# Four graph layers on one core: three of five weight splits in the second layer's projections, and the short tile's update behind the low halves

### What is the reference?

```python
# layer 0
a_norm = dis[:, None] * adj * dis[None, :];  h = (a_norm @ x) @ W.T + b
# layer 1
s = (x @ W_Q) @ (x @ W_K).T * adj / sqrt(512);  h = softmax(s) @ (x @ W_V)
# layer 2
s = q @ k.T / sqrt(512) + adj + adj;            h = softmax(s) @ (x @ Wv.T + bv)
# layer 3
h = relu((dinv * (adj + I) * dinv @ x + x) @ W + b)
```

### What was edited?

In layer 0 only M1 and V1 are split. M2, V2 and V3 are loaded when layer 0 has ended, reduced by DVE in layer 1's projections (steps 7 to 9 of 22), scaled at step 12, and split and stored at steps 13 to 16 and after. The space comes from pT, `blocks` and `columns`; so the x tiles that layer 0 hands to layer 1 arrive in two slots of qT, where it was five of `blocks`. Transfers that overwrite `columns`, and the first use of pT, wait for the three stores. In both attention layers, DVE's `update` of the short tile (tile 0) is moved in the step of tile 1 from chunk 0 to chunk 2, behind `split_lo_of` of the second half; only a copy of its accumulator (`take_parts`) and, in layer 1, the count of nonzeros stay at chunk 0. `normalise` and `flip_x` of it move by one chunk.

```diff
-UNITS = 5
+UNITS = 2
+LATE_LARGEST, LATE_SCALE, LATE_SPLIT = 7, 12, 13
+        late_whole = [pT_whole[:, 0:KD * D], pT_whole[:, PT_HALF:PT_HALF + KD * D], blocks_flat[:, 0:KD * D]]
+        late_halves = [columns_halves, late_whole[0].bitcast(F16).rearrange("p (h n) -> p h n", h=2), columns_halves]
-            return X_RING // 2 if l == 1 else X_RING
+            return 2 if l == 1 else X_RING
-        UNIT_ORDER = (M1, M2, V1, V2, V3)
+        UNIT_ORDER = (M1, V1)
+        LATE = (M2, V2, V3)
+            def late_load(i):
+                if i < 2:
+                    sp.wait_ge(used, TILES - 1 + i)
+                    sp.wait_ge(kept[i], 16 * TILES // 2)
+                    sp.dma_start(late_whole[i], parked_dram[PARKED[LATE[i]]]).then_inc(late_in[i], 16)
+                    return
+                sp.dma_start(late_whole[i]..., w3...).then_inc(late_in[i], 16)
+            def late_store(i):
+                sp.wait_ge(late_lo, i + 1)
+                sp.dma_start(split_dram[STORED[LATE[i]]]..., late_halves[i]).then_inc(late_stored[i], 16)
...
                     fetch_turned(1, TILES - 1)
+                    for i in (2, 0, 1):
+                        late_load(i)
+                    for i in range(3):
+                        late_store(i)
...
+            def late_high(i):
+                act.wait_ge(late_scaled, 1)
+                if i == 1:
+                    act.wait_ge(late_lo, 1)
+                if i == 2:
+                    act.wait_ge(late_stored[0], 16)
+                which = LATE[i]
+                nc.scalar.activation(late_halves[i][:, 0, :], late_whole[i], ACT.Copy, scale=...).then_inc(late_hi, 1)
...
+                        if l == 1 and LATE_SPLIT <= t < LATE_SPLIT + 3:      # ACT, projections
+                            late_high(t - LATE_SPLIT)
...
+                        if l == 1 and LATE_LARGEST <= t < LATE_LARGEST + 3:  # DVE, projections
+                            late_largest(t - LATE_LARGEST)
+                        if l == 1 and t == LATE_SCALE:
+                            late_scales()
+                        if l == 1 and LATE_SPLIT < t <= LATE_SPLIT + 3:
+                            late_low(t - LATE_SPLIT - 1)
...
+                            second = isinstance(t, int) and t == 1
+                            if c == 0 and second:
+                                take_parts()
+                                if l == 1:
+                                    nonzero(2, 0)
+                            elif c == 0 and not first:
-                            if c == 0 and not first:
                                 update(t - 1, 1 - s)
...
                                 chunk_max(t + 1, 1 - s, c - 1)
...
+                            if second and c == 2:
+                                update(0, 0)
                             if not first:
-                                if c == 3:
+                                if c == (4 if second else 3):
                                     normalise(t - 1, 1 - s)
-                                if c == 4:
+                                if c == (5 if second else 4):
                                     flip_x(t - 1, 1 - s)
```

More of the change, by code:

```diff
@@ L193, in graph_layers @@
         parts = sb("parts", [P, 2])
+        late_max = sb("late_max", [P, 3])
+        late_bound = sb("late_bound", [P, 3])
         short_top = sb("short_top", [P, 1])
@@ L208, in graph_layers @@
         X_FIRST = (5, 5, 10)
+        PT_HALF = BLOCKS * P // 2
+        columns_halves = columns_flat[:, 0:KD * D].bitcast(F16).rearrange("p (h n) -> p h n", h=2)
+        late_whole = [pT_whole[:, 0:KD * D], pT_whole[:, PT_HALF:PT_HALF + KD * D], blocks_flat[:, 0:KD * D]]
+        late_halves = [columns_halves, late_whole[0].bitcast(F16).rearrange("p (h n) -> p h n", h=2), columns_halves]
         def x_group(g):
@@ L222, in x_ring @@
         def x_ring(l):
-            return X_RING // 2 if l == 1 else X_RING
+            return 2 if l == 1 else X_RING
         def x_arrival_slot(l, t):
             r, half = t % x_ring(l), X_RING // 2
+            if l == 1:
+                return qT[:, r, :, :, :].rearrange("p h k n -> p (h k n)").bitcast(F32)
             return (blocks_flat, columns_flat)[r // half][:, (r % half) * D:(r % half + 1) * D]
@@ L285, in graph_layers @@
         UNIT_SLOT = M1_SLOT
-        UNIT_ORDER = (M1, M2, V1, V2, V3)
+        UNIT_ORDER = (M1, V1)
+        LATE = (M2, V2, V3)
         PARKED = {M2: 0, V2: 1}
-        unit_halves = columns_flat[:, 0:KD * D].bitcast(F16).rearrange("p (h n) -> p h n", h=2)
-        first_halves = w16[:, :, :, :].rearrange("p h k n -> p h (k n)")
+        unit_halves = w16[:, :, :, :].rearrange("p h k n -> p h (k n)")
         bank = [ctx.enter_context(nc.psum_tensor(f"bank{i}", [P, 512], F32)) for i in range(8)]
@@ L328, in graph_layers @@
         unit_in = sem("unit_in")
+        late_in = [sem(f"late_in{i}") for i in range(3)]
+        late_set = sem("late_set")
+        late_all = sem("late_all")
+        late_scaled = sem("late_scaled")
+        late_hi = sem("late_hi")
+        late_lo = sem("late_lo")
+        late_stored = [sem(f"late_stored{i}") for i in range(3)]
         early_set = sem("early_set")
@@ L525, in unit_load @@
             def unit_load(u):
-                which = UNIT_ORDER[u]
                 sp.wait_ge(split_lo, u + 1)
                 sp.wait_ge(parked, 16 * len(PARKED))
[L530 to L534, removed]
+                sp.dma_start(slot3(UNIT_SLOT), wv1.rearrange("(k p) n -> p k n", p=P)).then_inc(unit_in, 16)
+            def late_load(i):
[4 more added lines that the diff above has]
+                    return
+                sp.dma_start(late_whole[i].rearrange("p (k n) -> p k n", k=KD), w3.rearrange("(k p) n -> p k n", p=P))\
+                    .then_inc(late_in[i], 16)
+            def late_store(i):
+                sp.wait_ge(late_lo, i + 1)
+                sp.dma_start(split_dram[STORED[LATE[i]]].rearrange("p (h n) -> p h n", h=2), late_halves[i]).then_inc(late_stored[i], 16)
             def unit_store(u):
@@ L571, in move @@
                     at_least(sp, half_lo[h], n)
+                    if l == 1 and isinstance(t, int) and t == 1:
+                        for stored in late_stored:
+                            sp.wait_ge(stored, 16)
                     if not isinstance(t, int):
@@ L762, in _ @@
                     load_x(l + 1, 1, 1)
+                if l == 0:
+                    pool.wait_ge(late_set, 1)
+                    nc.gpsimd.partition_all_reduce(late_bound[:, :], late_max[:, :], P, RMAX).then_inc(late_all, 1)
             for s in range(2):
@@ L1101, in _ @@
                     act.wait_ge(scales_set, 1)
-                    nc.scalar.activation(first_halves[:, 0, :], slot(W0T), ACT.Copy, scale=early_scale[:, 0:1]).then_inc(split_hi, 1)
+                    nc.scalar.activation(unit_halves[:, 0, :], slot(W0T), ACT.Copy, scale=early_scale[:, 0:1]).then_inc(split_hi, 1)
                 elif o < 3:
@@ L1112, in unit_hi @@
                     .then_inc(split_hi, 1)
+            def late_high(i):
[5 more added lines that the diff above has]
+                which = LATE[i]
+                nc.scalar.activation(late_halves[i][:, 0, :], late_whole[i], ACT.Copy, scale=scale[:, which:which + 1]).then_inc(late_hi, 1)
             def first_x_hi(t):
@@ L1141, in move_second_half @@
                     at_least(act, half_lo[1], inner(l, 1))
+                    for stored in late_stored:
+                        act.wait_ge(stored, 16)
                     for i in (2, 3):
@@ L1373, in _ @@
             dve.wait_ge(split_hi, 1)
-            nc.vector.scalar_tensor_tensor(first_halves[:, 1, :], slot(W0T), early_scale[:, 0:1], first_halves[:, 0, :],
+            nc.vector.scalar_tensor_tensor(unit_halves[:, 1, :], slot(W0T), early_scale[:, 0:1], unit_halves[:, 0, :],
                                            ALU.mult, ALU.subtract).then_inc(split_lo, 1)
@@ L1382, in unit_largest, with late_largest @@
                     dve.wait_ge(unit_in, 16 * u)
-                biggest = largest(which, slot(UNIT_SLOT))
-                if which == M2:
+                largest(which, slot(UNIT_SLOT)).then_inc(bounds_set, 1)
+            def late_largest(i):
+                dve.wait_ge(late_in[i], 16)
+                biggest = nc.vector.tensor_reduce(late_max[:, i:i + 1], late_whole[i], AX.X, ALU.max, apply_absolute_value=True)
+                if LATE[i] == M2:
                     step(biggest)
@@ L1387, in unit_largest, with late_scales, late_low @@
                     step(nc.vector.tensor_scalar(amax[:, 6:7], amax[:, 6:7], 2.0 ** -9, None, ALU.mult))
-                    biggest = nc.vector.tensor_tensor(amax[:, M2:M2 + 1], amax[:, M2:M2 + 1], amax[:, 6:7], ALU.max)
-                biggest.then_inc(bounds_set, 1)
+                    biggest = nc.vector.tensor_tensor(late_max[:, i:i + 1], late_max[:, i:i + 1], amax[:, 6:7], ALU.max)
+                if i == 2:
```

(26 more changed lines are left out.)

### What does the profiler show before the change?

The page is one execution under the profiler, slowest core; times in us unless marked ns, Lnnn a source line. Parts: engine busy times, 40 slices in busy tenths (PEclk is TensorE's granted clock), DMA queues, the critical chain, the costliest instruction groups (busy, mean ns, idle before and its releaser), DMA issues. The chain is left out here.

```text
span 2287.1 us, 33826 instructions
## 1 busy us (share of the span) xinstructions
PE 2238.6 (98%) x12843; PEld 1144.0 (50%) x12843; DVE 1407.3 (62%) x2667; ACT 555.1 (24%) x741; POOL 162.2 (7%) x292
## 2 busy tenths in 40 slices
PE   7989999999999999999999999999999999999998
PEld 4545555555545555555544544555555544444443
DVE  5886666654777676776675566666666667333332
ACT  3873333222222122112223221222122123200000
POOL 0001101110000000000000000000000000011110
PEclk8999999999999999999999999999999999999999
DMA  9747877860444444444442233444444336144342
GB/s 366 293 173 270 308 268 271 293 208 1 130 124 119 119 119 126 126 117 126 114 146 96 94 104 111 118 120 126 122 122 121 106 116 198 39 139 149 143 144 78
DMA packets 121699, 346.81 MB, mean 152 GB/s; under 512 B 22150, under 2 KB 55942, under 8 KB 103528
## 3 DMA queue, kind: packets, MB, share of 16 engines
q1 hardware_dynamic: 106552, 296.45, 40.3%
q0 software_dynamic: 14288, 47.66, 6.2%
q10 hardware_dynamic: 768, 1.44, 0.3%
HBM read 209.32 MB, written 78.49 MB: 126 GB/s over the span
## 5 line engine op out<-in xcount | busy, mean ns | idle before, releaser
L1011 PE MATMUL bank<-v,pT 128*128 128x512 f16 x5248 | 1160.0, 379 | 8.9 <-DVE pT L1506 8.5
L1011 PEld LDWEIGHTS bank<-v,pT 128*128 128x128 f16 x5248 | 511.3, 98 | 594.0 <-issue 12.8
L880 PE MATMUL bank<-xT,qT 128*128 128x512 f16 x3024 | 590.9, 354 | 0.0
L880 PEld LDWEIGHTS bank<-xT,qT 128*128 128x128 f16 x3024 | 279.5, 98 | 297.6 <-issue 2.4
L1154 ACT ACTIVATE pT<-columns 128x1408 f16<-128x1408 f32 x80 | 109.9, 1377 | 559.1 <-DMA columns<-blocks 559.1
L849 PE MATMUL bank<-w,xT 128*128 128x512 f16 x1056 | 231.4, 379 | 2.0 <-ACT v L1128 1.2
L1217 ACT ACTIVATE arow<-arow,negmax,const 128x2708 f32<-128x2708 f32 x42 | 111.0, 2644 | 363.5 <-DVE negmax L1657 192.2
L1436 DVE STREAM_TRANSPOSE blocks<-arow 128x2688 f32<-128x2688 f32 x40 | 119.1, 2978 | 120.6 <-ACT arow L1217 120.6
L849 PEld LDWEIGHTS bank<-w,xT 128*128 128x128 f16 x1056 | 102.5, 98 | 126.8 <-issue 5.8
L1639 DVE TENSOR_REDUCE cmax<-arow 128x1 f32<-128x512 f32 x252 | 151.5, 615 | 2.5
L1515 DVE SCALAR_TENSOR_TENSOR pT<-bank,ascale,pT 128x512 f16<-128x512 f32 x132 | 87.9, 678 | 93.0 <-ACT pT L1175 92.5
(11 more groups left out here) (225 smaller groups left out, 1374.5 us busy)
## 6 DMA issues: line engine op xcount, KB each, us to landing
arow<-in_adj SPq DMA_DIRECT2D x67, 1354.0 KB, 15.7
columns<-blocks SPq DMA_DIRECT2D x624, 88.0 KB, 2.1
turned_adjacency<-pT SPq DMA_DIRECT2D x22, 1376.0 KB, 6.1
pT<-turned_adjacency SPq DMA_DIRECT2D x22, 1376.0 KB, 5.8
x_rows<-xn POOLq DMA_DIRECT2D x66, 256.0 KB, 2.4
x_turned<-xt SPq DMA_DIRECT2D x264, 64.0 KB, 4.6
xr<-x_rows POOLq DMA_DIRECT2D x66, 256.0 KB, 3.1
blocks<-x_turned SPq DMA_DIRECT2D x46, 256.0 KB, 5.0
```

The costliest lines, as they stand in the source:

```text
L880: last = nc.tensor.matmul(b[:, 0:w], qT[:, s, qh, k, :], xT[:, xh, k, 512 * c:512 * c + w], start=(n == 0), stop=(n == 3 * KD - 1))
L1011: last = nc.tensor.matmul(out_bank[s][:, :], pT[:, s, ph * TILES + k, :], v16[:, k, vh, :], start=(k == 0 and ph + vh == 0), stop=(k == TI ...
```

### How long did it take before?

| what | value |
|---|---|
| time, median of 3 | 2291.08 us (2289.27 to 2291.81) |
| profiled execution: its time, its span | 2288.69 us, 2287.1 us |
| PE busy | 2238.6 us, 98% |
| DVE, ACT busy | 62%, 24% of the span |
| DVE, ACT busy from 500 to 560 us (layer 1's projections) | 24.67 us, 15.45 us |
| PE idle, released by DVE's low half of pT (L1506) | 8.5 us in 5 waits, longest 2.9 us |
| DVE reduction 128x512 fp32 (L1639), low half of v 128x512 (L1486) | 615 ns, 689 ns |
| ACT high half 128x1408 fp32 (L1154) | 1377 ns |
| short tile's update in layer 2, after its fold | 1302.20 to 1305.18 us |
| short tile's update in layer 1, after its fold | 593.26 to 595.59 us |
| layer 1, tile 2: second low half done; aggregation begins | 633.10 us; 635.07 us |

### What was predicted before the run?

PE was taken to bound the kernel, other engines counting only where PE waits. 2.0 (late weights) + 3.0 (layer 2) + 0.4 (layer 1) = 5.4 us, less 0.4: 2291.1 + 5.0 = 2296.1 us, between 2290 and 2301 us.

### Faster or slower?

About level: a run takes 0.27% more time than it did.

The changed kernel takes 2295.24 us (median of 14 runs, 2291.87 to 2300.01) beside 2289.74 us of the kernel before (14 runs, 2287.0 to 2292.5). The ratio is 1.0027 (6.2 us), 95% interval 1.0020 to 1.0034: slower by 4.6 to 7.8 us. The profiled executions have spans of 2292.1 us and 2287.1 us, 5.0 us apart.

A forecast was written before the change was run, and what follows sets the result against it.

The forecast's parts named there:

- the late weights: Layer 1's projections: alternating splits end one to five microseconds after PE wants the last banks for the first query, 2.0 us lost.
- a lighter layer 0: Layer 0: PE is busy without a gap, so removed work returns nothing, except 0.4 us for small gaps that may close.
- The main cause: Both attention layers: the moved update goes ahead of tile 2's row maximum; 3.0 us lost in layer 2, 0.4 in layer 1.
- Tile 1's low halves gain nothing: Layer 2, tile 1: DVE stood idle 2.78 us for ACT, which waited for the columns' moves, so the stall stays.
- Layer 2 was forecast to lose 3.0 us: Layer 2, tile 2: the update's 3.0 us go ahead of the row maximum, nothing in the chain is slack.
- Layer 1 was forecast to lose 0.4 us: Layer 1, tile 2: the update takes 2.3 us, the same chain has 2.0 us to spare, so 0.4 us is lost.
- The case for a faster kernel: Projections absorb late work, tile 2's earlier scores mostly offset the update, tile 1's stalls go: 2287 us; faster by over 0.2%: 0.08.

The follow-up runs named there:

- spare work behind: Kernel before plus two unused DVE reductions per attention layer in tile 1's step, behind the second low half: 2296.52 us, ratio 1.0028.
- spare work ahead: Kernel before plus the same two unused DVE reductions one chunk earlier, just ahead of the first low half: 2290.87 us, ratio 1.0011.

### Why was the prediction right?

The forecast was 2296 us, slower by 5.0 us: 3.4 us from the moved update, 2.0 us from the late weights, less 0.4 us for a lighter layer 0. Measured were 2295.24 us and a loss of 4.6 to 7.8 us. The main cause was the forecast one; the terms for the late weights and for layer 0 were not borne out. Taken step by step:

- **The main cause, as forecast.** The change moved the short tile's update, 2.3 us of DVE work in layer 1 and 3.0 us in layer 2, out of a stretch in which DVE waited for ACT, which itself waited for the moves of the columns, into one with little or no slack: behind tile 1's low halves and ahead of tile 2's row maximum. From there the delay goes through ACT's exponentials, DVE's turn, sixteen moves, and the split, to the aggregation for which PE waits: tile 2's aggregation began 1.18 us later behind tile 1's in layer 1, and 2.58 us later in layer 2. With the moved update alone the kernel took 2293.93 us, 1.0019 times the kernel before (4.3 us); with all the late weights and the update back in its place it took 2290.1 us, 1.0005 times, which can't be told from none. Two spare reductions of 3.04 us in the place of the moved update delayed tile 2 by 4.0 us over both layers; in the idle stretch they delayed the tiles by 0.7 us.
- **Tile 1's low halves gain nothing, as forecast.** PE's wait ahead of tile 1 was 1.41 us in layer 1 before and after, and 2.89 us before and 2.99 us after in layer 2, while DVE's own wait ahead of layer 2's first low half rose from 2.78 to 7.42 us. The wait that ends last there is ACT's for the moves.
- **Layer 2 was forecast to lose 3.0 us and lost 2.6 us.** The row maximum came the full 2.96 us later, but the moves up to the second high half took 0.38 us less. The 0.83 us for which PE already waited there before did show that the chain had no slack.
- **Layer 1 was forecast to lose 0.4 us and lost 1.2 us, and 2.2 us with the moved update alone.** The term was 2.3 us of work less 2.0 us of slack, and both were nearly right: the exponentials began 2.28 us later behind tile 1. What it left out is that the moves need not take the same time. From the first move's issue to the second high half it was 11.57 us before, 12.29 us after (0.72 us more) and 13.33 us with the moved update alone (1.76 us more). Delay and longer moves together, less what reached PE, leave 1.8 us of slack in both kernels, and in the one with the spare work behind the low halves. Why the moves landed later isn't shown.
- **The late weights were forecast to cost 2.0 us at layer 1's first query; this step failed.** PE has no gap there: 228 matmuls take 49.37 us before, after and with the late weights alone. The forecast let the last low half of v that the query needs end one to five microseconds too late; it ended about 0.8 us before the query. The alternation of the splits was as forecast (ACT waited 3.08 us for the first low half and 1.42 us for the first store), but a low half took DVE 2.34 us and not 2.7 us, and the chain as a whole was shorter than assumed.
- **A lighter layer 0 was to give back 0.4 us of small gaps; this failed too.** DVE fell by 9.4 us and ACT by 5.9 us in 100 us, and PE did 532 matmuls in both. From PE's last gap of layer 0, ahead of the splits that the change takes away, to the end of the layer the kernels took 275.77 us before and after. The forecast itself had PE without a gap there, and that part was right.
- **The case for a faster kernel, 2287 us, was half right.** It let the projections absorb all the late work, which they did, and the earlier scores of tile 2 make up for most of the moved update, so that tile 1's stalls of 1.4 and 2.9 us go. Those stalls stayed, for the reason above.

So the closeness of the sum is in part luck. At the places that it named, the trace shows 0 + 2.6 + 1.2 + 0 = 3.8 us and not 5.0: the 2.0 us for the late weights aren't there, and happen to fill a part of the measured loss that this trace doesn't locate. The time came near also because the forecast started from 2291.1 us, the median of three runs, where 14 runs give 2289.74 us.

What stays open: behind layer 0 the profiled executions are 4.0 us apart, and the times say 4.6 to 7.8 us. What makes up the rest in the other runs isn't shown; it may be moves that land later in some of them, as between the 11.57 and the 13.33 us above. The profiled run after was 1.0 us later at the end of layer 0 as well, but wholly from the first 217 us, where the work is the same. By the times, the late weights' own cost is known only to be under 3.2 us; in the trace with the late weights alone no stretch between PE's last gap of layer 0 and tile 1 of layer 2 is more than 0.05 us longer than before.

### What carries over to other kernels?

Ahead of moving work out of the way of a wait, look at what ends that wait last: if the engine idles right behind the work, the work was in a free place, and the new place has to be as free. An engine at 62% can still be the whole critical path for a few microseconds, at the start of a pipeline, where the second tile's chain starts late; cost a moved piece by what comes next in the program of its engine, up to the next point where the bounding engine waits. Work added where the idle time is spread over many buffers can be free: here some 17 us of DVE's work (an estimate: three reductions of 2.3 us, three low halves of 2.3 us, and 3 us for the scales) went under 57 us of projections with six banks, and PE didn't wait. But it was worth nothing either, since PE hadn't waited where it was taken away.

### What did the runs show of the hardware, unexpected?

TensorE's clock fell behind a wait of 3 us, and the cost was in part hidden by the next wait. The 64 matmuls of tile 1 in layer 2 take 13.97 us in the profile before and 15.66 us after, 1.69 us more. PE's weight loads there stand 0.427 us apart for eight matmuls, where they are 0.216 us apart at other times. The granted clock by stretch, kernel after, the wait of 2.99 us lying ahead of the second line (columns: stretch, length, PE, PEld, DVE, ACT, POOL busy, clock, DMA share, GB/s):

```profile
1310.00:1315.00 5.00, 5.00 (x29) 2.43 (x27) 3.31 (x6) 3.67 (x6) 0.00 (x0) 1.00 1.01 425
...
1318.50:1320.00 1.50, 1.45 (x6) 0.67 (x7) 1.43 (x4) 0.00 (x0) 0.00 (x0) 0.82 0.00 0
1320.00:1321.00 1.00, 1.00 (x3) 0.30 (x2) 0.93 (x3) 0.00 (x0) 0.00 (x0) 0.50 0.00 0
1321.00:1322.00 1.00, 1.00 (x4) 0.40 (x3) 0.89 (x4) 0.00 (x0) 0.00 (x0) 0.50 0.00 0
...
1323.00:1325.00 2.00, 2.00 (x11) 0.90 (x10) 2.00 (x5) 0.00 (x0) 0.00 (x0) 1.00 0.00 0
```

The kernel before kept the full clock at the same place, behind a wait of 2.89 us:

```profile
1316.27 13.97 PE L1011 MATMUL bank<-v,pT 128*128 128x512 f16 x64 [2.89 <-DVE pT L1506]
```

```profile
1317.70:1318.70 1.00, 1.00 (x7) 0.45 (x5) 1.00 (x3) 0.00 (x0) 0.00 (x0) 1.00 0.00 0
1318.70:1320.70 2.00, 2.00 (x11) 0.92 (x10) 2.00 (x5) 0.00 (x0) 1.13 (x2) 1.00 0.35 129
```

Half clock is 1.2 GHz, full is 2.4 GHz. The Trainium skill, page "TensorE: Matmul & The Clock Gate", section "What's actually happening", says that the clock has these two levels and that idling lowers it; the trace agrees, with 0.50 between 1320 and 1322 us behind a wait of 2.99 us. The same page, section "Wait — 56ns, not 53.3ns?", gives 426.7 ns and 215.7 ns from start to start for 512 columns at the two levels; the traces have 0.427 and 0.216 us.

The fall is not the change's doing. It is in five of the six profiles (1.3 to 1.7 us), the one with the late weights alone among them, whose program there is that of the kernel before and whose wait was 2.94 us. The waits behind which it fell were 2.89 to 2.99 us, and behind the 2.89 us of the kernel before it didn't; what decides between the two isn't shown, and neither is how often it falls in the runs of the kernel before that were not profiled. Where tile 2's chain has time to spare it costs: 31.90 us from tile 1 to tile 2 with the late weights alone and with the spare work ahead, which is 30.21 us, the distance without any wait, and the 1.69 us. Where tile 2 has to wait for its low halves anyway it is hidden: 33.54 us with the moved update alone, of which 1.48 us are PE's wait; with the clock up the wait would be some 3.2 us (an estimate, 1.48 + 1.69) and the distance the same. So against the kernel before, whose tile 2 waited 0.83 us at full clock, the fall costs 0.7 us with the late weights alone. The loss of the changed kernel is not made of it: its tile 2 began after a wait of 1.73 us at 33.79 us, and layer 1 lost its 1.18 us at full clock.

All this time PE counts as busy. The Trainium skill, page "Perfetto Trace Analysis", section "Identifying the Most-Contended Engine", says that TensorE's busy share doesn't tell how near it is to its peak; here it is 98% before and after, though tile 1 took 1.69 us longer for the same 64 matmuls.

Another stall of PE, on the low halves of pT, comes and goes. At tile 4 of layer 2 PE waited 1.84 us in the profile before, 1.86 us after, 1.88 us with the spare work behind and 1.22 us with the moved update alone, and not at all in the two kernels in which tile 2 didn't wait. The second high half of that tile waited 6.04 us for the moves in the profile before and 4.04 us with the late weights alone. The stretch to the end is 1.4 to 1.6 us shorter in those two. What ties it to tile 2 was not tried.
